# Attention bias by short bf16 products and rows of q and k, batches 0 and 1 re-ordered, and a third PSUM bank in the dense up products

### What is the reference?

```python
# x: 8 x 256 x 128; 16 heads of 8; 8 experts of width 352, the top 2 used; inputs scaled so that routing is spread
def attn(x):
    q, k, v = (x @ qkv_w.T).reshape(B, N, 3, H, D).transpose(2, 0, 3, 1, 4)
    q, k = q * cos + rotate_half(q) * sin, k * cos + rotate_half(k) * sin
    a = einsum('bhqd,bhkd->bhqk', q, k) * D ** -0.5
    diff = minimum(pos[None, :] - pos[:, None], 0)          # key - query, not above 0
    a = a + diff * slopes[:, None, None] * 8.0              # 16 slopes, one for each head
    return merge(softmax(a) @ v) @ proj_w.T + proj_b
def ffn(x):
    w, idx = top_k(softmax(x @ router_w), 2)
    h = gelu(einsum('td,edf->tef', x, w1)) * einsum('td,edf->tef', x, v1)
    y = einsum('tef,efd->ted', h, w2)
    return sum(w[:, :, None] * take(y, idx), 1) + bias
x = x + 0.5 * ffn(layernorm(x))
x = x + attn(layernorm(x))
x = x + 0.5 * ffn(layernorm(x))
```

### What was edited?

The bias inside a diagonal tile is now cut at blocks of 32 positions. Bias between blocks of 32 goes through rows of q and k: integers on one side, three bf16 parts of the slopes on the other, written by 13 transfers for each of the three operand buffers (5 before). Inside a diagonal tile two 256-column products with `near_hi` and `near_lo` give way to four bf16 products of 96 rows and 64 columns. The tables for this are built by iotas and small operations on GpSimd, VectorE and ScalarE in the dense part, in place of 32 `near_hi` and 32 `near_lo` operations. The scatters of attention are issued one by one, each after a given second-pass score tile. For batches 0 and 1 several pieces move to other slots. The dense part's two up products take three banks in turn, not one bank each.

```diff
+LW = 32
+LB, LQ, LP = N // LW - 1, P // LW, 3 * LW
...
+PACE = [1, 7, 9, 10, 11, 12]
...
-S1_LATE = [0, 0, 0, 1, 1, 1, 2, 2, 2, 2, 2, 2, 1, 0, 0, 0]
+S1_LATE = [0, 0, 0, 0, 1, 1, 2, 2, 2, 2, 2, 2, 2, 0, 0, 0]
...
-    return 8 if b == 0 else 0
+    return (8, 1)[b] if b < 2 else 0
...
-def near_parts(n):
-
-    per = [2, 2, 2, 2, 1, 1] + [2] * 11
-    return range(sum(per[:n]), sum(per[:n + 1])) if n < len(per) else range(0)
+def bias_rows(n):
+
+    first = [0, 2, 4, 6, 8, 9, 10, 11, 12, 13] + [13 + (26 * j + 20) // 21 for j in range(1, 22)] + [13 * RING]
+    return range(first[n], first[n + 1])
...
+        dense_ring = bank[0], bank[1], bank[7]
+        dense_a, dense_v = [dense_ring[2 * i % 3] for i in range(3)], [dense_ring[(2 * i + 1) % 3] for i in range(3)]
...
-                    sp.wait_ge(wu_lo_done, 1)
-                    sp.dma_start(far_v, far).then_inc(far_landed, 16)
-                if 1 <= n <= RING:
-                    i = n - 1
-                    if i == 0:
-                        sp.wait_ge(zero_done, 2 * RING)
-                    sp.dma_start(qs[i][FAR:FAR + 3, :, :], ones_rows[0:3]).then_inc(rows_landed, 16)
-                    sp.dma_start(ks[i][FAR + 3:FAR + 6, :, :], ones_rows[3:6]).then_inc(rows_landed, 16)
-                    sp.dma_start(ks[i][S1_ROWS:S2_ROWS, :, :], ones_rows[6:8]).then_inc(rows_landed, 16)
-                if n == 4:
-                    sp.wait_ge(far_step, 5)
-                    sp.dma_start(d_far.rearrange("l s h n -> h l s n"), far_l).then_inc(far_out, 16)
-                if 5 <= n < 5 + RING:
-                    i = n - 5
-                    if i == 0:
-                        sp.wait_ge(far_out, 16)
-                    sp.dma_start(ks[i][FAR:FAR + 3, :, :], d_far[:, 0]).then_inc(rows_landed, 16)
-                    sp.dma_start(qs[i][FAR + 3:FAR + 6, :, :], d_far[:, 1]).then_inc(rows_landed, 16)
+                    sp.wait_ge(zero_done, 2 * RING)
+                    sp.wait_ge(ints_done, 8)
+                    sp.wait_ge(row_slopes_done, H)
+                for j in bias_rows(n):
+                    bias_row(j // 13, j % 13)
                 if 10 <= n < 15:
                     stack_level(0, (0, 0, 0, 1, 1)[n - 10], (0, 1, 2, 0, 1)[n - 10])
                 if n == 15:
...
+            def bias_row(i, j):
+
+                if j == 12:
+                    sp.dma_start(ks[i][S1_ROWS:S2_ROWS, :, :], ones_rows[6:8]).then_inc(rows_landed[min(i, 1)], 16)
+                    return
+                part, to = j // 2 % 3, FAR + j // 2
+                q_to, k_to = [x[i][to:to + SPREAD * (LB - 1) + 1:SPREAD, :, :] for x in (qs, ks)]
+                if j < 6:
+                    if j % 2:
+                        sp.dma_start(k_to, row_slopes[LW * part + LB + 1:LW * part + 2 * LB + 1]).then_inc(rows_landed[min(i, 1)], 16)
+                    else:
+                        sp.dma_start(q_to, row_ints[0:LB, 0, None, :].broadcast_to([LB, H, N])).then_inc(rows_landed[min(i, 1)], 16)
+                else:
+                    if j % 2:
+                        sp.dma_start(k_to, row_ints[0:LB, 1, None, :].broadcast_to([LB, H, N])).then_inc(rows_landed[min(i, 1)], 16)
+                    else:
+                        sp.dma_start(q_to, row_slopes[LW * part:LW * part + LB]).then_inc(rows_landed[min(i, 1)], 16)
 
...
+            def places():
+
+                for p in range(3):
+                    at = slice(LW * p, LW * p + LW)
+                    for k, (to, pattern, base, step) in enumerate(((at_row[at, :], [[1, N]], -LW, -LW), (at_diag[at, :], [[1, LW]], 0, -1),
+                                                                   (at_near[at, :, :], [[-LW, LQ], [1, P]], 0, -1))):
+                        if p or k:
+                            pool.wait_ge(at_done, 3 * p + k)
+                        else:
+                            pool.wait_ge(nmr_done[0], 3)
+                        nc.gpsimd.iota(to, pattern, base=base, channel_multiplier=step, allow_small_or_imprecise_dtypes=True
+                                       ).then_inc(at_done, 1)
+                pool.wait_ge(at_done, 9)
+                nc.gpsimd.iota(at_tile[:, :, :], [[-LW, LQ], [1, P]], base=0, channel_multiplier=0,
+                               allow_small_or_imprecise_dtypes=True).then_inc(at_done, 1)
+
+            def slope_parts():
+
+                pool.wait_ge(slope_done, 1)
+                nc.gpsimd.tensor_copy(slope_b[:, :], slope8[0:LP, :]).then_inc(part_step, 1)
+                pool.wait_ge(part_step, 1)
+                nc.gpsimd.tensor_copy(slope_part[:, :], slope_b[:, :]).then_inc(part_step, 1)
+                for p in (1, 2):
+                    for k, at in enumerate([slice(LW * x, LW * x + LW) for x in range(p, 3)]):
+                        first = 2 + 3 * k if p == 1 else 8
+                        pool.wait_ge(part_step, first)
+                        nc.gpsimd.tensor_tensor(slope_rest[at, :], (slope8 if p == 1 else slope_rest)[at, :], slope_part[at, :],
+                                                ALU.subtract).then_inc(part_step, 1)
+                        pool.wait_ge(part_step, first + 1)
+                        nc.gpsimd.tensor_copy(slope_b[at, :], slope_rest[at, :]).then_inc(part_step, 1)
+                        pool.wait_ge(part_step, first + 2)
+                        nc.gpsimd.tensor_copy(slope_part[at, :], slope_b[at, :]).then_inc(part_step, 1)
...
+            def paced_scatter(b, i):
+                pool.wait_ge(s2_full, 16 * b + PACE[i])
+                scatter2(b - 2, [2 * b - 4 + i // 2], [i % 2])
+
...
-                    scatter2(b - 2)
+                    for i in range(3):
+                        paced_scatter(b, i)
...
-            def near_high(i, h):
-                if i == 0 and h == 0:
-                    act.wait_ge(slope_done, 1)
-                nc.scalar.activation(near_hi[i][:, h, :], dist_t_sb if i else dist_sb, ident_f, scale=slope8[:, h:h + 1]
-                                     ).then_inc(near_hi_done, 1)
+            def row_slope(h):
+
+                if h == 0:
+                    act.wait_ge(part_step, 11)
+                    act.wait_ge(ints_done, 3)
+                nc.scalar.activation(row_slopes[:, h, :], row_step[:, :], ident_f, scale=slope_part[:, h:h + 1]
+                                     ).then_inc(row_slopes_done, 1)
...
-                    for j in (2 * (i - 8), 2 * (i - 8) + 1):
-                        near_high(j // H, j % H)
+                    row_slope(i - 8)
...
-                    if s == 1 + shift(b) and b + 2 < B:
+                    if s == (1 + shift(b) if b else 13) and b + 2 < B:
                         values(b + 2)
                     if s == 2 and b >= 1:
                         oT_copy(b - 1, 1)
                     if s == 7 and b == 0:
                         ln_at(2)
-                    if s == 13 and b == 0:
-                        ln_at(3)
-                    if s == (6 if b else 13) and b + 2 < B:
+                    if s == (6 if b else 11) and b + 2 < B:
                         part(b + 2, 0)
                     if s == 7 and b >= 1:
                         aT_copy(b - 1)
-                    if s == (8 if b else 15) and b + 2 < B:
+                    if s == (8 if b else 12) and b + 2 < B:
                         part(b + 2, 1)
+                    if s == 15 and b == 0:
+                        ln_at(3)
                     if s == 10:
                         oT_copy(b, 0)
                         if b >= 1:
                             ln2(b - 1)
-                    if s == max_slot(b) and b + 1 < B:
...
-            def near_low(i, h):
-                dve.wait_ge(near_hi_done, i * H + h + 1)
-                nc.vector.scalar_tensor_tensor(near_lo[i][:, h, :], dist_t_sb if i else dist_sb, slope8[:, h:h + 1],
-                                               near_hi[i][:, h, :].bitcast(F32), ALU.mult, ALU.subtract).then_inc(near_done, 1)
...
+            def near_integers(x):
+
+                if x == 0:
+                    nc.vector.tensor_scalar(in_tile[:, 0], at_tile[:, :, :], LW - 0.5, -1.0, ALU.is_lt, ALU.mult).then_inc(ints_done, 1)
+                else:
+                    nc.vector.tensor_scalar(in_tile[:, 1], at_tile[:, :, :], 0.0, None, ALU.is_ge).then_inc(ints_done, 1)
+                dve.wait_ge(ints_done, x + 4)
+                nc.vector.scalar_tensor_tensor(near_ints[:, x], at_near[:, :, :], 0.0, in_tile[:, x], ALU.min if x else ALU.max,
+                                               ALU.mult).then_inc(near_done, 1)
+
+            def near_parts():
+
+                dve.wait_ge(part_step, 11)
+                nc.vector.scalar_tensor_tensor(near_slopes[:, :, :], at_diag[:, None, :].broadcast_to([LP, H, LW]), 0.0,
+                                               slope_part[:, :, None].broadcast_to([LP, H, LW]), ALU.is_equal, ALU.mult
+                                               ).then_inc(near_done, 1)
...
```

(148 more changed lines are left out.)

### Where does the old version spend its time?

The page is one execution under the profiler, slowest core; times in us unless marked ns, Lnnn a source line. Parts: engine busy times, 40 slices in busy tenths (PEclk is TensorE's granted clock), DMA queues, the critical chain, the costliest instruction groups (busy, mean ns, idle before and its releaser), DMA issues.

```text
span 479.3 us, 10912 instructions
## 1 busy us (share of the span) xinstructions
PE 429.3 (90%) x3447; PEld 367.3 (77%) x3447; DVE 310.2 (65%) x935; ACT 238.3 (50%) x585; POOL 237.3 (50%) x321
## 2 busy tenths in 40 slices
PE   0999989989999898699999899999888999999990
PEld 0888878879899775487777677877667989999880
DVE  3776887867777484395959586857545575444762
ACT  3845543444343546255565646563664544444441
POOL 7367797555543314034445353514350766683441
PEclk9999999989999999899999999999998999999996
DMA  8991121214231111230221111110021122323522
GB/s 231 296 140 52 50 89 31 70 48 110 70 83 45 33 44 29 61 90 14 57 57 51 51 47 46 44 48 23 14 85 44 57 80 78 110 67 105 158 78 77
DMA packets 50633, 35.51 MB, mean 74 GB/s; under 512 B 5754, under 2 KB 47706, under 8 KB 50538
## 3 DMA queue, kind: packets, MB, share of 16 engines
q1 hardware_dynamic: 45140, 23.90, 20.1%
q0 software_dynamic: 4784, 10.54, 6.4%
q10 hardware_dynamic: 656, 0.40, 0.4%
HBM read 15.37 MB, written 13.01 MB: 59 GB/s over the span
## 4 chain that ended last, share of the span: by engine, by line
PE 49%; issue 6%; DVE 5%; ACT 5%; DMA 3%; POOL 3%; ACTq 1%; SPq 1%; POOLq 0%; DVEq 0%
PE bank L1494 7%; PE bank L1590 5%; PE bank L1629 4%; PE bank L1614 4%; PE bank L1476 4%; PE bank L1487 4%; PE bank L1478 3%; PE bank L1477 3%; PE bank L1593 3%; PE bank L1594 2%; POOL yp L540 2%; PE bank L1617 2%; PE bank L1618 2%; DMA qk_rows<-wd 2%; ACTq L874 1%
## 5 line engine op out<-in xcount | busy, mean ns | idle before, releaser
L540 POOL DMA_INDIRECT yp<-scr,dest x77 | 76.8, 997 | 88.1 <-ACT scr L774 79.5
L1267 DVE TENSOR_REDUCE nm<-bank 128x2 f32<-128x512 f32 x128 | 84.0, 685 | 42.2 <-PE bank L1594 40.2
L881 ACT ACTIVATE stage<-bank 128x512 f32<-128x512 f32 x128 | 74.1, 596 | 70.5 <-PE bank L1618 64.5
L1494 PE MATMUL bank<-wd,scr 128*128 (+1 forms) x462 | 65.3, 278 | 1.3 <-ACT scr L767 1.3
L1158 DVE TENSOR_TENSOR scr<-bank,scr 128x352 f32<-128x352 f32 x77 | 40.2, 522 | 39.6 <-ACT scr L787 38.8
L767 ACT ACTIVATE scr<-bank 96x128 f32<-96x128 f32 x77 | 21.0, 273 | 86.4 <-DVE scr L1141 84.0
L1476 PE MATMUL bank<-wu,xbT 128*128 x154 | 56.9, 370 | 6.1 <-DVE scr L1158 3.4
L1494 PEld LDWEIGHTS bank<-wd,scr 128*128 128x128 f32 (+1 forms) x462 | 58.2, 193 | 2.0 <-issue 1.7
L1590 PE MATMUL bank<-qk_rows 126*128 126x256 bf16 x256 | 50.8, 280 | 4.7 <-DMA qk_rows<-lev 4.1
L1614 PE MATMUL bank<-qk_rows 128*128 128x256 bf16 x256 | 49.9, 277 | 3.5 <-DMA qk_rows<-wd 2.8
L1478 PE MATMUL bank<-wu,xbT 128*128 x154 | 50.4, 327 | 0.0
(11 more groups left out here) (218 smaller groups left out, 942.9 us busy)
## 6 DMA issues: line engine op xcount, KB each, us to landing
qk_rows<-lev SPq DMA_DIRECT2D x96, 64.0 KB
scr<-xs SPq DMA_DIRECT2D x77, 64.5 KB, 1.9
stage<-yp SPq DMA_DIRECT2D x8, 256.0 KB, 4.4
scr<-yp SPq DMA_DIRECT2D x6, 256.0 KB, 3.0
stage<-in_w SPq DMA_DIRECT2D x8, 176.0 KB, 3.8
stage<-in_v SPq DMA_DIRECT2D x8, 176.0 KB, 5.0
xs<-qk_rows SPq DMA_DIRECT2D x3, 451.5 KB, 10.9
yp<-scr,dest POOLq DMA_INDIRECT x77
```

The costliest lines, as they stand in the source:

```text
L540: nc.gpsimd.indirect_dma_start(out=yp[PHASE[n]][:, :], out_offset=bass.IndirectOffsetOnAxis(ap=dest[:, n:n + 1], axis=0), in_=ysb[:, n % Y ...
L881: nc.scalar.activation(probs[:, g % RING, kt, 2 * (hp % 2):2 * (hp % 2) + 2, :], psS2[(b * 16 + j) % 3][:, :].rearrange("p (h n) -> p h n" ...
L1267: nc.vector.tensor_reduce(nm[:, qt, 2 * hp:2 * hp + 2], psS1[i % 2][:, :].rearrange("p (h n) -> p h n", h=2), AX.X, ALU.max, negate=True). ...
L1494: i = nc.tensor.matmul(ph[n % len(ph)][:, 3 * P:4 * P], hTs[0:w, n % 2, k * P:(k + 1) * P], wd[0:w, bass.ds(experts[n], 1), k, :].rearrang ...
```

### How fast was the old version?

| | before |
|---|---|
| median of 3 runs | 484.43 us (482.05 to 485.48) |
| the profiled execution | 481.56 us, span 479.3 us |
| PE busy | 429.3 us, 90% |
| PEld, DVE, ACT, POOL busy | 367.3, 310.2, 238.3, 237.3 us |
| 200 to 340 us: PE, DVE, ACT busy in each 20 us | 18.2 to 20.0, 13.0 to 16.2, 9.5 to 12.3 us |
| 190 to 200 us: PE busy, granted clock | 5.80 of 10 us, 0.90 |
| 20 to 80 us (dense part): PE busy | 57.7 of 60 us |

### What was expected?

The prediction took TensorE to set the pace, busy about 97% between 200 and 340 us. It summed 484.4 - 12 (score units) - 2 (hole) - 1 (banks) + 2 (transfers and tables) to 472 us, 8 times in 10 within 463 to 482.

### Did it help?

Slower: a run takes 2.6% more time than it did.

The changed kernel takes 496.51 us (median of 10, 492.98 to 501.39) against 484.63 us before (10 runs): a ratio of 1.0258, interval 1.0216 to 1.03, so 2.6% slower. The ratio and its interval go by the fast runs alone; the medians as they stand, in which two of the ten runs of the changed kernel (500.04 and 501.39 us) were slow ones, give 1.0245. The profiled execution took 491.68 us, 4.8 us under the median; its span is 489.9 us, where that of before was 479.3.

The account below looks back on a forecast made before the run.

Parts of the forecast that it names:

- Scatters issued singly: GpSimd: no term for pacing; scatters named only as work behind ten iotas and eleven slope operations.
- Score units, 0.05 us saved each, 12 us in all: TensorE in attention: four short products at 0.16 to 0.24 us replace two taking 0.25; 256 units, about 12 us less.
- the 40 to 60 assumed: Score units on TensorE: estimated ns for each 64-column bf16 product, since two short ones started 40 ns apart.
- The hole at 185 to 197 us, 2 us net: Batch 2 score waits: earlier projections, splits and maxima could close about 3 us; faster TensorE gives part back.
- Three banks in the dense part, under 1 us: Dense up products: bank exchanges already show no visible gap, so three banks bring under 1 us.
- 24 more row transfers and the GpSimd tables, 2 us lost: Transfers on the expert blocks' queue, iotas and slope operations ahead of GpSimd's scatters: about 2 us lost.
- Work taken from VectorE lies off the path: VectorE and ScalarE: the small work taken from them lies off the path; no time credited.
- The strongest way to be slower: Score units: short products over 80 ns, weight loads not hidden; 0.08 us more a unit, 20 us, about 500 us.
- the 10% given to slower: Whole kernel: chance 0.10 of being slower by over 1%, against 0.73 faster by over 1% and 0.17 within 1%.

Follow-up runs that it names:

- the run without the gap: The changed kernel with the 26 bias-row transfers of operand buffers 1 and 2, and the wait for them, left out: 489.25 us, ratio 1.0125.

### Why was the prediction wrong?

The forecast was 472 us (8 times in 10 within 463 to 482), 12 less than before, from cheaper score units; the kernel came out 12 us slower. The main cause is a part of the change that the sum left out: the paced scatters. Taking them out of the changed kernel brings it from 496.5 to 477.7 us, 1.1% below the kernel before; putting them alone into the kernel before makes it 3.9% slower, 500.5 us. A smaller second cause is the issue time of the added row transfers: with 26 of them left out, the kernel took 489.3 us.

- **Scatters issued singly.** The forecast gave them no term; they stand in it only as work that comes after the new GpSimd tables. That is the step that failed. Each scatter is still about 1 us, but the third of a batch waits for TensorE's ninth second-pass tile, and GpSimd's program is in order: the split of q and k for the batch after next stands behind it. ScalarE, also in order, stops at its part of the split; the copy for the output projection is behind that; TensorE reaches the projection right after its ninth tile and stops. Between 200 and 360 us ScalarE's wait for the split rose from 4.4 to 21.3 us, TensorE's for the copy from 0.5 to 12.8 us. TensorE's standing also cost it clock: over 200 to 340 us the mean granted clock was 0.93, before 0.99, and with the scatters at once 0.98. The added wait was in the diff and the order of the three programs in the kernel. The profile before had a sign as well: ScalarE already waited for this split in five batches (4.4 us in all), so GpSimd had no slack there to lose. With only the third scatter moved behind the splits and the pacing kept, TensorE's wait for the copy fell to 1.3 us and the time to 487.2: the loop is a third to a half of the loss. The rest came with the pacing too, since taking all of it out gives the whole back; other work behind the paced scatters, such as the deviations for the layer norm, then shows waits, but how the rest divides was not tried.
- **Score units, 0.05 us saved each, 12 us in all.** Direction right, unit under-estimated: a unit went from 0.47 to 0.37 us at full clock, twice the saving forecast. Of the unit's 0.37 us, two 256-column products take 0.22, so the four short ones take 0.15, about 37 ns each with their weight loads, under the 40 to 60 assumed. The Trainium skill, in TensorE: Matmul & The Clock Gate, section Back-to-back issue gap, has a sustained 81 ns for a load and a 128-column product; the products here have 64 columns, which that section gives no sustained figure for, and the trace puts them at less than half of it. 256 units at 0.10 would be 26 us, but without pacing attention is only 11 us shorter (182.7 for 193.7). Part of the rest is given back to waits that TensorE's old pace had hidden: for row maxima on VectorE, 4.5 us between 200 and 360 us where there were 0.3, and for the copy ahead of the router logits, 5.1 where there were 3.1. With the pacing out, the row maxima on VectorE are the largest line of the chain that ended last between 180 and 340 us (15.6%). And TensorE, with more idle time, was granted a mean clock of 0.95 over the stretch instead of 0.99; 4% of 183 us is 7 us, an estimate of what that can cost. That the total of this term lands on 11 where 12 was forecast is luck: two errors that cancel.
- **The hole at 185 to 197 us, 2 us net.** The forecast put a wait of 4.1 us for stacked rows and one of 2.8 us for the row of maxima in it; of the 2.8 only 1.4 lies there, the rest behind 200 us. The 4.1 us wait is gone, and the first output projection comes 37.2 us after attention's start instead of 43.4. Cheaper units and the new order give this together, and were not parted.
- **Three banks in the dense part, under 1 us.** The dense part ended at 76.8 us for 77.4. But over all profiles it ended at 75.9 to 77.1 us with three banks and at 77.1 and 77.4 without, so a gain, if there is one, is no larger than that spread. Not tried alone.
- **24 more row transfers and the GpSimd tables, 2 us lost.** The transfers were named and the cost was three to five times too small: 6.4 us come back when 26 of them are left out with the pacing in, 9.8 with the pacing out. What the tables cost was not tried. Each bias-row issue holds SyncE mostly 0.7 to 0.9 us; between 95 and 124 us the chain that ended last is SyncE's issues and table reads almost end to end, the last stacked rows of batch 0 leave about 6 us later than before, TensorE stands 4.9 us, and the 20 us around it run at a mean granted clock of 0.83. The forecast gave no issue time for a transfer. The Trainium skill, in DMA: Bandwidth & Descriptors, section Issuing engines are not separate DMA queues, calls the time to initiate a transfer usually small relative to the transfer; here the issue time in one queue, added up, was what bound.
- **Work taken from VectorE lies off the path.** Open. TensorE waited 2.7 us for VectorE's products between 95 and 200 us before, and 0.4 in the changed kernel; whether the dropped VectorE table work did this was not tried. With both losses out attention starts at 160.5 us, 3.5 earlier than before, but 16 cheaper units ahead of it (1.6) and the earlier end of the dense part in that profile (1.5) nearly make that up.
- **The strongest way to be slower was named as short products over 80 ns each.** They cost less than half of that. The slowdown came from elsewhere, so the 10% given to slower had the wrong reason as well as the wrong size.

With the pacing out and the 26 rows left out, the kernel took 465.6 us (3.2% under before). That is a mark for what the new products can bring and not a finished kernel, since the rows are part of the computation.

### What carries over to other kernels?

When a diff adds a wait on one in-order engine, write down what stands behind it there and who needs that: a 1 us operation that waits for the busiest engine's progress can close a loop through two more in-order engines. Here it cost about the same with that engine's old work (3.9%) and with its cheaper work (3.7%). Price added transfers by issue time in their queue, beside what the queue already carries. And when a bound engine's unit gets cheaper, look for the waits that its old pace hid: here 11 of 26 us came through.

### What did the runs show of the hardware?

- Four bf16 products of 96 rows and 64 columns, each with a weight load of its own, take about 0.15 us, 37 ns each, between 256-column bf16 products of 0.11 us.
- A gap of TensorE is paid twice. Up products of an expert block in the changed kernel, two ahead of the 4.9 us gap and two behind it (start us, length):

```profile
117.00 0.33 PE L1558 MATMUL bank<-wu,xbT 128*128 x1
117.17 0.32 PE L1559 MATMUL bank<-wu,xbT 128*128 x1
...
128.62 0.49 PE L1557 MATMUL bank<-wu,xbT 128*128 x1
128.91 0.49 PE L1558 MATMUL bank<-wu,xbT 128*128 x1
```

  They start 0.17 us apart ahead of it and 0.29 behind it, 1.7 times as far. The granted clock was 1.00 of full speed from 115 to 120 us and 0.50 from 127 to 130 us, right behind the gap, the higher and the lower of its two levels (2.4 and 1.2 GHz); from 131 us it was 1.00 again. The mean of 120 to 140 us was 0.83; in the run without the gap it was 1.00. The kernel before shows the same behind its own hole at 193 to 197 us: 0.50 from 199 to 201 us.
- Issues of bias rows of 56 KB took SyncE mostly 0.7 to 0.9 us each, those of stacked rows of 64 KB mostly 0.6 to 0.9 us, those of a block of 64.5 KB of rows from HBM mostly 0.34 us: the issue time did not follow the bytes.
